# Graph attention over 4,096 nodes: Y opened three chunks ahead, U and V of a tile in turn, and the last factor applied behind the product

## The chip, the cores and the metric

One core of one Trainium2 chip. The metric is device time in microseconds, the median over executions of the same program on the same inputs; the slowest core is the only one.

## What is computed

```python
x = x + gnn(layernorm(x), in2, adj, a1, a2)
x = x + layernorm(x) @ W.T + bias

def gnn(h, in2, adj, a1, a2):            # N = M = 4096, D = 128
    e = h @ a1 + (in2 @ a2).T            # one number per pair
    e = where(e > 0, e, 0.2 * e)
    att = softmax(where(adj > 0, e, -9e15), axis=1)
    att = 0.1 * att * sum(adj, axis=1) + 0.9 * adj
    return att @ in2
```

x and adj are float32; adj holds zeros and ones.

## The kernel before

exp of a leaky sum of two terms splits: where e is positive it is a product of one factor per row and one per column, where e is negative of two others. So the kernel never forms att. For each row of x it needs three products over the 4,096 columns: U, a 0/1 mask of the edges with positive e ("plus") times in2 weighted by the first column factors; V, the mask of the other edges ("minus") times in2 weighted by the second ones; and Y, adj times in2 itself. A column of ones gives the denominators and the degree. Each weight is held as a high and a low float16 half side by side, 257 or 258 columns, so that one matmul with a 128x128 piece of mask or adjacency as its stationary operand does both.

The rows go in 16 chunks of 256, two tiles of 128 each. A product of one tile is 32 matmuls (four quarters of eight) into one accumulator; acc_u, acc_v and acc_y hold one PSUM bank per tile. One chunk is 192 matmuls. Every engine runs a queue that is written out by hand, and the work of chunk c on it is called slot c here.

- GpSimd (POOL) loads a chunk of adj in four quarters, cast to bfloat16 on the way, into one of four buffers (load_adj), works out the row factors (row_sums, factors), the weights' factor columns (factor_columns) and the norm's deviation factor (post, last_rstd).
- ScalarE (ACT) makes, per quarter, eight tests of the sign of e (sign_tests, L488) in two half buffers, then exp of the row factors, the first scaling of U (numerator, L501) and the copies out of PSUM.
- VectorE (DVE) makes plus and minus from a test and the adjacency (masks, L875 and L878), takes Y out of PSUM and adds x (linear_part, L890 to L896: y_left counts it), and joins U, V and Y (epilogue, L908 to L932: tile_left counts it). In the opening it also forms the row dots s2, their maximum by way of TensorE (L678, L680), and the low halves of the weights (low_y L1011, value_u L1020, low_u L1030, low_v L1038).
- TensorE (PE) runs the products, two transposes (turn, L620) and the linear layer (linear, L645) per chunk, and spreads s1 over partitions for the first five chunks (spread, L631). From chunk 5 on s1 goes by DRAM on SP's queue (store_s1, L284 and L288).

In the opening PE has Y of chunks 0 and 1 as soon as adjacency and weights are there, then chunk 0's masked products quarter by quarter (masked_quarter), with Y of chunk 2 between them. From slot 1 on, Y runs two chunks ahead:

```python
elif c in PAIRED:                       # slots 3 to 13
    masked_pair(acc_u, ...); turn(c - 1)
    masked_pair(acc_v, ...)
    y_pair(c + 2, (f + 2) % BUFS)
    linear(c - 1)
```

In pairs (pair, L660) the matmuls of the two tiles take turns with the same moving operand; outside them (quarter, L651) 32 matmuls go into one accumulator. A product waits per quarter for plus_ready or minus_ready, and at its start for tile_left of the chunk before; Y waits for adj_landed of each quarter and for y_left. In slots 14 and 15 there is no Y.

At the end, chunk 15's tiles are finished one by one: last_moments (L1119), POOL's last_rstd (L452, L455), last_normal (L1126), turn_tile (L807), a copy by ACT, linear_tile (L813), last_finish (L1134), and the output's DMA (L323).

## Time and profile before

| what | value |
|---|---|
| median of 3 runs | 385.27 us (384.86 to 386.11) |
| the profiled execution, its own time | 384.49 us |
| its span, first to last instruction | 382.7 us |
| mean granted clock of TensorE | 0.993 |
| busy: PE, DVE, ACT, POOL | 94%, 81%, 65%, 36% of the span |
| adjacency, 64 loads of 512 KB written | 61.1% of 16 DMA engines' span |

The profile is of one execution. Times on its timeline count from the first instruction. The 1.8 us between span and time lie outside the program's instructions.

### The profile page before, as it was taken

The page shows a single profiled execution, that of the slowest core. Times are in us where ns is not written, and L with a number is a line of the kernel's source. Part 1 is how long each engine was busy: PE and PEld are TensorE (multiplying, and loading weights), DVE is VectorE, ACT ScalarE, POOL GpSimd, SP SyncE. Part 2 cuts the span into 40 slices and gives each one's busy share as a digit, 9 for nine tenths or more (in the row PEclk, how much of TensorE's full clock was granted, in tenths as well). Part 3 has the DMA queues.
Part 4 walks back from the last instruction along what each step waited for, and adds up shares of the span by engine and source line. Part 5 has one row for each costly group of instructions (what it writes and reads, how often), then busy time and mean ns, then how long its engine had stood idle before and what let it go on. Part 6 is the DMA issues. An engine that isn't in the chain of part 4 may idle for free.

```text
span 382.7 us, 8770 instructions
## 1 busy us (share of the span) xinstructions
PE 360.1 (94%) x3195; PEld 313.7 (82%) x3195; DVE 311.0 (81%) x791; ACT 246.9 (65%) x630; POOL 136.3 (36%) x257
## 2 busy tenths in 40 slices
PE   1589999999999999999999999999999999999991
PEld 1477888888888888888888888888888888888880
DVE  5999889989978787796968778698887979889633
ACT  4798989787661947658192856839294776777010
POOL 4598041515250706144160705326070613110111
PEclk9999999999999999999999999999999999999997
DMA  7999996666668989799998988996867610010000
GB/s 254 231 214 213 223 184 143 122 141 122 143 16 163 111 125 146 63 210 18 196 77 151 120 82 188 20 221 50 184 89 118 151 29 15 0 16 16 14 15 16
DMA packets 21769, 44.12 MB, mean 115 GB/s; under 512 B 5078, under 2 KB 13020, under 8 KB 21724
## 3 DMA queue, kind: packets, MB, share of 16 engines
q0 software_dynamic: 9216, 33.56, 61.1%
q1 hardware_dynamic: 12508, 9.98, 9.4%
q8 instruction: 26, 0.43, 0.4%
q14 instruction: 19, 0.16, 0.2%
HBM read 74.97 MB, written 2.11 MB: 201 GB/s over the span
## 4 chain that ended last, share of the span: by engine, by line
PE 85%; DVE 6%; ACT 5%; issue 1%; DMA 1%; SPq 0%; POOLq 0%; POOL 0%; DVEq 0%
PE acc_y L660 23%; PE acc_v L660 22%; PE acc_u L660 22%; PE acc_u L651 6%; PE acc_v L651 6%; PE acc_y L651 4%; ACT steep L488 3%; PE small L645 2%; DVE plus L998 2%; DMA plus<-in 1%; PE turned L620 1%; ACT minus L545 1%; ACT weights_v L536 1%; ACT weights_u L530 0%; DVE plus L875 0%
## 5 line engine op out<-in xcount | busy, mean ns | idle before, releaser
L488 ACT ACTIVATE steep<-s_bc,steep_s 128x256 bf16<-128x256 f32 x512 | 209.2, 497 | 80.8 <-DMA s_bc<-s_rows 74.8
L660 PE MATMUL acc_y<-weights_y,adj_all 128*128 128x257 f16 x896 | 103.7, 275 | 2.0 <-DVE lin L896 1.3
L875 DVE TENSOR_TENSOR plus<-adj_all,steep 128x2048 bf16<-128x2048 bf16 x64 | 78.5, 1226 | 27.1 <-ACT steep L488 27.1
L660 PEld LDWEIGHTS acc_y<-weights_y,adj_all 128*128 128x128 bf16 x896 | 87.5, 98 | 15.6 <-DVE lin L896 1.6
L660 PE MATMUL acc_v<-weights_v,minus 128*128 128x258 f16 x832 | 95.2, 273 | 0.0
L660 PE MATMUL acc_u<-weights_u,plus 128*128 128x258 f16 x816 | 93.3, 273 | 0.0
L660 PEld LDWEIGHTS acc_v<-weights_v,minus 128*128 128x128 bf16 x832 | 80.8, 97 | 11.2
L660 PEld LDWEIGHTS acc_u<-weights_u,plus 128*128 128x128 bf16 x816 | 79.1, 97 | 11.1 <-DVE post_st L932 0.2
L878 DVE TENSOR_TENSOR minus<-adj_all,plus 128x2048 bf16<-128x2048 bf16 x64 | 78.4, 1225 | 2.2
L394 POOL TENSOR_SCALAR post_var<-post_mv 128x2 f32<-128x2 f32 x15 | 3.2, 215 | 178.4 <-DVE post_mv L939 178.4
L352 POOL DMA_DIRECT2D adj_all<-adj x64 | 36.2, 584 | 6.6 <-DMA plus<-in 4.6
L501 ACT ACTIVATE num<-acc_u,ac 128x129 f32<-128x129 f32 x32 | 10.3, 363 | 28.3 <-PE acc_u L660 15.3
L651 PE MATMUL acc_u<-weights_u,plus 128*128 128x258 f16 x208 | 24.6, 273 | 0.5 <-DVE post_st L932 0.5
L651 PEld LDWEIGHTS acc_u<-weights_u,plus 128*128 128x128 bf16 x208 | 20.2, 97 | 3.7 <-DVE post_st L932 0.8
L913 DVE SCALAR_TENSOR_TENSOR num<-acc_v,ac,num 128x129 f32<-128x129 f32 x32 | 11.3, 353 | 14.6 <-PE acc_v L660 7.8
L651 PE MATMUL acc_v<-weights_v,minus 128*128 128x258 f16 x192 | 22.5, 273 | 0.0
L651 PEld LDWEIGHTS acc_v<-weights_v,minus 128*128 128x128 bf16 x192 | 18.7, 97 | 2.7
L404 POOL TENSOR_TENSOR late<-x,bias_bc 128x128 f32<-128x128 f32 x30 | 13.5, 467 | 7.5 <-DVE late L960 7.5
L651 PE MATMUL acc_y<-weights_y,adj_all 128*128 128x257 f16 x128 | 15.0, 273 | 0.0
L651 PEld LDWEIGHTS acc_y<-weights_y,adj_all 128*128 128x128 bf16 x128 | 12.5, 98 | 1.8
L362 POOL TENSOR_TENSOR pre_rstd<-pre_var,neg_half 128x2 f32<-128x2 f32 x16 | 12.3, 772 | 1.3
L928 DVE SCALAR_TENSOR_TENSOR x<-num,zc,lin 128x128 f32<-128x128 f32 x32 | 11.3, 352 | 1.4 <-DVE zc L925 0.3
(99 smaller groups left out, 301.8 us busy)
## 6 DMA issues: line engine op xcount, KB each, us to landing
adj_all<-adj POOLq DMA_DIRECT2D x64, 512.0 KB, 14.0
x_pre<-x SPq DMA_DIRECT2D x16, 128.0 KB, 10.6
plus<-in SPq DMA_DIRECT2D x4, 512.0 KB, 5.6
x_res<-x SPq DMA_DIRECT2D x16, 128.0 KB, 11.3
out<-late SPq DMA_DIRECT2D x15, 128.0 KB, 4.1
s_bc<-s_rows SPq DMA_DIRECT2D x11, 128.0 KB, 8.5
s_rows<-pre_s SPq DMA_DIRECT2D x11, 1.0 KB
out<-late SPq DMA_DIRECT2D x2, 64.0 KB, 2.3
```

Source lines behind the costliest of these rows:

```text
L352: nc.gpsimd.dma_start(adj_b[n % BUFS][:, q * QJ:(q + 1) * QJ, :].rearrange("p a b -> p (a b)"), adj[n, q]).then_inc(adj_landed[n % BUFS][q ...
L362: nc.gpsimd.tensor_tensor(pre_rstd[b][:, :], pre_var[:, :], neg_half[:, :], ALU.pow).then_inc(pre_pool, 1)
L404: last_add = nc.gpsimd.tensor_tensor(x1_bias[:, t, :], x1[b][:, t, :], bias_bc[:, :], ALU.add)
L488: ins = nc.scalar.activation(steep[:, h, k, :], s1_bc[b][:, :], ACT.Relu, bias=steep_s2[:, jt:jt + 1], scale=STEEP)
L501: nc.scalar.activation(num[t][:, :], acc_u[t][:, 0:WC], ACT.Copy, scale=ac[b][:, 0, t:t + 1]).then_inc(num_ready, 1)
L645: ins = nc.tensor.matmul(ffn_ps[:, cols(t)], xn_t[:, cols(t)], wt_sb[:, :], start=True, stop=True)
L651: ins = nc.tensor.matmul(acc[:, 0:width], left[:, jt, cols(t)], right[:, jt, :, :].rearrange("p a b -> p (a b)")[:, 0:width], start=(jt == ...
L660: ends[t] = nc.tensor.matmul(acc[t][:, 0:width], left[:, jt, cols(t)], right[:, jt, :, :].rearrange("p a b -> p (a b)")[:, 0:width], start ...
L875: nc.vector.tensor_tensor(plus[b][:, qs, :], adj_b[f][:, qs, :], steep[:, q % 2, :, :], ALU.is_gt).then_inc(plus_ready, 1)
L878: nc.vector.tensor_tensor(minus[b][:, qs, :], adj_b[f][:, qs, :], plus[b][:, qs, :], ALU.subtract).then_inc(minus_ready, 1)
L913: nc.vector.scalar_tensor_tensor(out=num[t][:, :], in0=acc_v[t][:, 0:WC], scalar=ac[b][:, 2, t:t + 1], in1=num2[t][:, :], op0=ALU.mult, op ...
L928: nc.vector.scalar_tensor_tensor(out=x1[b][:, t, :], in0=num2[t][:, 0:D], scalar=zc[t][:, 2:3], in1=lin2[b][t][:, :], op0=ALU.mult, op1=AL ...
```

## The change

- **Y three chunks ahead.** AHEAD = 3 replaces the distance of two. The opening's Y now takes in chunk 3, behind chunk 0's last masked quarter. Slots 1 to 11 do Y of chunks 4 to 14, slot 13 that of chunk 15, slots 12, 14 and 15 none (y_chunk). linear_part(2) moves ahead in DVE's slot 0, lin2 and deg get a third buffer, and the first sum is written over x_res, so x_res is loaded four chunks ahead of its slot, when y_left shows it free (load_res).
- **The opening's order.** low_y(0) stands behind the first quarter of s2, Y's first quarter ahead of the maximum's two matmuls, 12 and 6 matmuls on ident and ones (warm) around spread(0, 0). Adjacency's first quarter is issued alone ahead of row_sums; x_pre[1] and both x_res wait on SP for low_y(0). ACT tests the signs of quarter 1 ahead of its exp of bd, DVE makes value_u two quarters ahead, and the masked products and Y quarters interleave differently.
- **U and V in turn.** From slot 2 on each tile has both(): per quarter the 16 matmuls of U and V alternate. Tile 1 of the last chunk stays as it was. PAIRED is gone; DVE's order is masks 0, 1, epilogue of tile 0, masks 2, 3, epilogue of tile 1 in all these slots, and turn(c-1) follows both tiles.
- **The end.** last_centre subtracts the mean alone; last_finish multiplies the product by the deviation factor. Tile 1's product goes to acc_y[1].

```diff
-PAIRED = range(3, CHUNKS - 2)
+AHEAD = 3
@@
+        last_ps = [small[:, 0:P], acc_y[1][:, 0:P]]
@@
+        def y_chunk(c):
+            if c == CHUNKS - 3:
+                return CHUNKS - 1
+            return c + AHEAD if c + AHEAD < CHUNKS - 1 else None
@@ sync
+            def load_res(n, b):
+                sp.wait_ge(y_left, 2 * n - 2)
+                sp.dma_start(x_res[b][:, :, :], x[n]).then_inc(xres_landed[b], 16)
...
+            sp.wait_ge(wy_ready, 1)
             sp.dma_start(x_pre[1][:, :, :], x[1]).then_inc(xpre_landed[1], 16)
...
             store_s1(0, 0)
+            load_res(2, 0)
             store_s1(1, 1)
+            load_res(3, 1)
...
-                if c + 2 < CHUNKS:
-                    sp.wait_ge(y_left, 2 * c + 2)
-                    sp.dma_start(x_res[b][:, :, :], x[c + 2]).then_inc(xres_landed[b], 16)
...
+                if c + 4 < CHUNKS:
+                    load_res(c + 4, b)
@@ gpsimd
-            load_adj(0, (0, 1))
+            load_adj(0, (0,))
             row_sums(0, 0)
-            load_adj(0, (2, 3))
+            load_adj(0, (1, 2, 3))
@@ scalar
             sign_tests(0, 0, 0)
+            act.wait_ge(s2_signs, 2)
+            sign_tests(0, 1, 0)
             act.wait_ge(bd_arg_ready, 2)
...
-                    [0, 1, "first", "second", 2, "copies", 3] if c in PAIRED else \
                     [0, 1, "first", 2, 3, "second", "copies"] if ahead(c, 1) else \
@@ tensor
+            def both(t, b, c):
                 for q in range(QUARTERS):
+                    pe.wait_ge(plus_ready, 4 * c + q + 1)
+                    pe.wait_ge(minus_ready, 4 * c + q + 1)
+                    for jt in range(q * QJ, (q + 1) * QJ):
+                        last_u = nc.tensor.matmul(acc_u[t][:, 0:2 * WC], plus[b][:, jt, cols(t)],
...
+                        last_v = nc.tensor.matmul(acc_v[t][:, 0:2 * WC], minus[b][:, jt, cols(t)],
...
+            def warm(count):
+                for _ in range(count):
+                    nc.tensor.matmul(acc_v[0][:, 0:P], ident[:, :], ones[:, :], start=True, stop=True)
...
-                    masked_pair(acc_u, plus[b], w_u, plus_ready, u_done, c)
...
-                    masked_pair(acc_v, minus[b], w_v, minus_ready, tile_done, c)
-                    y_pair(c + 2, (f + 2) % BUFS)
-                    linear(c - 1)
...
+                else:
+                    for t in range(TILES):
+                        pe.wait_ge(tile_left, 2 * c + t - 1)
+                        both(t, b, c)
...
+                if y_chunk(c) is not None:
+                    y_pair(y_chunk(c), y_chunk(c) % BUFS)
                 linear(c - 1)
@@ vector
-                                               in1=lin[t][:, :], op0=ALU.mult,
+                                               in1=x_res[b][:, t, :], op0=ALU.mult,
...
+                if not inner(c):
+                    dve.wait_ge(u_low, QUARTERS)
+                    dve.wait_ge(v_low, QUARTERS)
+                    masks(1, 0, 1, 1)
+                    for t in range(TILES):
+                        linear_part(2, t, 0)
...
-                nc.vector.tensor_scalar(xn[:, t, :], x1[b][:, t, :], post_mv[:, t, 0:1],
-                                        post_rstd[:, t:t + 1], ALU.subtract, ALU.mult).then_inc(xn_ready, 1)
+                nc.vector.tensor_scalar(xn[:, t, :], x1[b][:, t, :], post_mv[:, t, 0:1], None,
+                                        ALU.subtract).then_inc(xn_ready, 1)
...
-                nc.vector.tensor_tensor(o_buf[b][:, cols(t)], ffn_ps[:, cols(t)], x1_bias[:, t, :],
-                                        ALU.add).then_inc(out_ready, 1)
+                dve.wait_ge(post_pool, 2 * n + 2 * t + 2)
+                nc.vector.scalar_tensor_tensor(out=o_buf[b][:, cols(t)], in0=last_ps[t],
+                                               scalar=post_rstd[:, t:t + 1], in1=x1_bias[:, t, :],
+                                               op0=ALU.mult, op1=ALU.add).then_inc(out_ready, 1)
```

How the rows move at three places follows; line numbers of the changed kernel differ from those of before. First TensorE's queue at the start of the program, before:

```order
L675 MATMUL turned<-late,ones 128x256 [waits a_landed,consts_ready]
L631 MATMUL small<-ident,pre_s_0 128x128 [waits pre_pool]
L631 MATMUL small<-ident,pre_s_0 128x128
L678 MATMUL acc_v<-ident,s_max 1x128 [waits smax_ready]
L680 MATMUL acc_v<-top,ones 128x1 [waits top_ready]
L660 MATMUL acc_y<-weights_y,adj_all 128x257 [waits adj_landed0_0,wy_ready]
L660 MATMUL acc_y<-weights_y,adj_all 128x257 x15
L660 MATMUL acc_y<-weights_y,adj_all 128x257 [waits adj_landed0_1,wy_ready]
```

and changed:

```order
L744 MATMUL turned<-late,ones 128x256 [waits a_landed,consts_ready]
L739 MATMUL acc_v<-ones,ident 128x128 x12
L642 MATMUL small<-ident,pre_s_0 128x128 [waits pre_pool]
L642 MATMUL small<-ident,pre_s_0 128x128
L739 MATMUL acc_v<-ones,ident 128x128 x6
L671 MATMUL acc_y<-weights_y,adj_all 128x257 [waits adj_landed0_0,wy_ready]
L671 MATMUL acc_y<-weights_y,adj_all 128x257 x15
L751 MATMUL acc_v<-ident,s_max 1x128 [waits smax_ready]
L753 MATMUL acc_v<-top,ones 128x1 [waits top_ready]
L671 MATMUL acc_y<-weights_y,adj_all 128x257 [waits adj_landed0_1,wy_ready]
```

Y's first quarter (L671) now stands ahead of the two matmuls on the maximum of s2, and 18 warm ones stand around the spread.

Second TensorE's queue around chunk 0's last masked quarter, up to chunk 1's first product; acc_u and acc_v mark the masked products, acc_y Y, whose wait names buffer and quarter (adj_landed2_1: chunk 2, quarter 1). Before:

```order
L660 MATMUL acc_u<-weights_u,plus 128x258 [waits u_low,plus_ready]
L660 MATMUL acc_u<-weights_u,plus 128x258 x15
L660 MATMUL acc_v<-weights_v,minus 128x258 [waits v_low,minus_ready]
L660 MATMUL acc_v<-weights_v,minus 128x258 x15
L660 MATMUL acc_y<-weights_y,adj_all 128x257 [waits adj_landed2_2]
L660 MATMUL acc_y<-weights_y,adj_all 128x257 x15
L660 MATMUL acc_y<-weights_y,adj_all 128x257 [waits adj_landed2_3]
L660 MATMUL acc_y<-weights_y,adj_all 128x257 x15
L631 MATMUL small<-ident,pre_s_0 128x128 [waits s1_ready,pre_pool]
L631 MATMUL small<-ident,pre_s_0 128x128
L651 MATMUL acc_u<-weights_u,plus 128x258 [waits tile_left,plus_ready]
```

and changed:

```order
L671 MATMUL acc_v<-weights_v,minus 128x258 x15
L671 MATMUL acc_y<-weights_y,adj_all 128x257 [waits adj_landed3_0,y_left]
L671 MATMUL acc_y<-weights_y,adj_all 128x257 x15
L671 MATMUL acc_y<-weights_y,adj_all 128x257 [waits adj_landed3_1]
L671 MATMUL acc_y<-weights_y,adj_all 128x257 x15
L671 MATMUL acc_y<-weights_y,adj_all 128x257 [waits adj_landed3_2]
L671 MATMUL acc_y<-weights_y,adj_all 128x257 x15
L671 MATMUL acc_y<-weights_y,adj_all 128x257 [waits adj_landed3_3]
L671 MATMUL acc_y<-weights_y,adj_all 128x257 x15
L642 MATMUL small<-ident,pre_s_0 128x128 [waits s1_ready,pre_pool]
L642 MATMUL small<-ident,pre_s_0 128x128
L662 MATMUL acc_u<-weights_u,plus 128x258 [waits tile_left,plus_ready]
```

The first row is the end of that masked quarter's V. Y of chunk 2 is now whole ahead of the masked quarter, and Y of chunk 3 stands behind it, ahead of the spread and of chunk 1.

Third VectorE's queue at the end of the program, chunk 15's tile 1, before:

```order
L932 BN_STATS post_st<-x_1 128x6 [waits epi_step]
L1119 BN_AGGR post_mv<-post_st 128x2 [waits tile_left]
L1134 TENSOR_TENSOR late<-small,late 128x128 [waits out_stored1,x1b_ready,ffn_done]
L1126 TENSOR_SCALAR late<-x_1,post_mv,post_rstd 128x128 [waits post_moments,post_pool]
L1134 TENSOR_TENSOR late<-small,late 128x128 [waits x1b_ready,ffn_done]
```

and changed:

```order
L941 BN_STATS post_st<-x_1 128x6 [waits epi_step]
L1131 BN_AGGR post_mv<-post_st 128x2 [waits tile_left]
L1137 TENSOR_SCALAR late<-x_1,post_mv 128x128 [waits post_moments]
L1146 SCALAR_TENSOR_TENSOR late<-small,post_rstd,late 128x128 [waits out_stored1,post_pool,x1b_ready,ffn_done]
L1146 SCALAR_TENSOR_TENSOR late<-acc_y,post_rstd,late 128x128 [waits post_pool,x1b_ready,ffn_done]
```

The normalisation (L1126) stood between the two output steps and waited for POOL's factor; now the centring (L1137) stands ahead of both, and both output steps wait for the factor.

## Rows read from the trace of the kernel before

**Rows 1.** The page, its part 1, and a row of its part 6 (KB each, us from issue to landing).
```profile
PE 360.1 (94%) x3195; PEld 313.7 (82%) x3195; DVE 311.0 (81%) x791; ACT 246.9 (65%) x630; POOL 136.3 (36%) x257
...
s_bc<-s_rows SPq DMA_DIRECT2D x11, 128.0 KB, 8.5
```

**Rows 2.** The chain that ended last, in a slot of the middle: start us, us, what.
```profile
233.03 7.08 PE acc_u L660 x64
...
247.42 7.09 PE acc_y L660 x64
...
254.96 1.11 PE acc_u L660 x10
```

**Rows 3.** Timeline of PE, opening: start us, us, engine, line, operation, tiles, [idle before, releaser].
```profile
15.21 8.93 PE L660 MATMUL acc_y<-weights_y,adj_all 128*128 128x257 f16 x64
25.46 5.49 PE L660 MATMUL acc_y<-weights_y,adj_all 128*128 128x257 f16 x48 [1.32 <-DVE lin L896]
31.60 1.95 PE L660 MATMUL acc_y<-weights_y,adj_all 128*128 128x257 f16 x16 [0.64 <-DMA adj_all<-adj]
...
55.53 1.06 PE L651 MATMUL acc_u<-weights_u,plus 128*128 128x258 f16 x8
57.10 1.07 PE L651 MATMUL acc_u<-weights_u,plus 128*128 128x258 f16 x8 [0.52 <-DVE post_st L932]
```

**Rows 4.** Windows, 15 to 50 us: length, busy per engine, clock granted, DMA share, GB/s.
```profile
15.00:50.00 35.00, 33.03 (x281) 27.89 (x281) 32.66 (x55) 31.95 (x79) 20.80 (x28) 1.00 1.06 216
```

**Rows 5.** Adjacency loads by line, those issued 11.2 to 11.7 and 35.9 to 37.6 us.
```profile
L352 POOL DMA_DIRECT2D adj_all<-adj x2: 537/537/537, 11.2 to 11.7; - x2
...
DMA to landing us min/median/max: 17.7/18.8/19.8
...
L352 POOL DMA_DIRECT2D adj_all<-adj x4: 550/561/658, 35.9 to 37.6; - x4
...
DMA to landing us min/median/max: 8.3/11.6/14.9
```

**Rows 6.** Timeline of DVE, opening.
```profile
38.35 1.22 DVE L1020 SCALAR_TENSOR_TENSOR minus<-plus,bd 128x1024 f32<-128x1024 f32 x1
39.49 1.22 DVE L875 TENSOR_TENSOR plus<-adj_all,steep 128x2048 bf16<-128x2048 bf16 x1
```

**Rows 7.** Timeline of ACT, opening, and under it of POOL.
```profile
15.93 0.26 ACT L554 ACTIVATE bd<-bd_arg 128x64 f32<-128x64 f32 x1 [1.22 <-DVE bd_arg L1053]
...
23.17 1.11 POOL L423 TENSOR_SCALAR weights_u<-b_rest 128x32 f16<-128x32 f32 x1
```

**Rows 8.** The chain in slot 14, one accumulator at a time.
```profile
342.66 3.58 PE acc_u L651 x32
```

**Rows 9.** One slot of the middle: its window, and the timeline of SP's queue in it.
```profile
232.87:254.79 21.92, 21.92 (x200) 19.31 (x198) 17.44 (x45) 13.86 (x36) 8.57 (x15) 1.00 0.94 117
...
238.03 0.40 SPq L284 DMA_DIRECT2D s_rows<-pre_s  x1
246.48 0.34 SPq L288 DMA_DIRECT2D s_bc<-s_rows  x1
```

**Rows 10.** Timeline of the end.
```profile
372.87 0.38 PE L813 MATMUL small<-wt_sb,late 128*128 128x128 f32 x2
...
375.32 0.18 DVE L1119 BATCH_NORM_AGGREGATE post_mv<-post_st 128x2 f32<-128x6 f32 x1
...
376.61 0.35 DVE L1126 TENSOR_SCALAR late<-x,post_mv,post_rstd 128x128 f32<-128x128 f32 x1 [0.88 <-POOL post_rstd L455]
...
377.83 0.80 PE L813 MATMUL small<-wt_sb,late 128*128 128x128 f32 x2 [0.37 <-ACT late L604]
```

**Rows 11.** Windows, 377 to 378 us.
```profile
377.00:378.00 1.00, 0.62 (x2) 0.33 (x3) 0.00 (x0) 0.28 (x1) 0.00 (x0) 0.54 0.00 0
```

**Rows 12.** Windows of Y's line, 15.2 to 24.2 us: PE and PEld busy, clock, DMA.
```profile
15.20:18.70 3.50, 3.49 (x17) 2.46 (x18) 1.00 1.06 213
18.70:24.20 5.50, 5.44 (x49) 4.52 (x47) 1.00 1.07 215
```

More of the change, by code:

```diff
@@ L760, in slot @@
                     pe.wait_ge(tile_left, 2 * c - 1)
[L761 to L762 removed]
+                    both(0, b, c)
                     turn(c - 1)
```

155 lines of the change are left out of this document (67 added, 88 removed).

## The prediction

> **What bounds the kernel now.** I read the page first, then the chain of waits, then the start and the end of the timeline. The page says TensorE: PE is busy for 94% of the span [rows 1]. The chain in order of time shows how: of one chunk U takes 7.08 us, Y 7.09 and V as much, and from one chunk's U to the next one's it is 21.93, the rest being the transposes and the linear part; nothing lies between the pieces [rows 2]. From 57.10 us to the end of V of chunk 15 every slot is like that. An edit between those times gains only where it makes matmuls cheaper, and loses if it opens a gap. What else is to be had lies ahead of 57.10 and behind 373.
>
> Ahead of it the timeline of PE dates the stops: chunk 0's Y begins at 15.21 and is through at 24.1, chunk 1's Y begins at 25.46 behind DVE's linear part, and its last quarter at 31.60 behind its DMA; then PE works on until it has done eight matmuls of chunk 1's U (55.53 plus 8 times 0.111, so 56.4), and stands until chunk 0's epilogue lets it go on at 57.10 [rows 3]. The first stretch is paced by DMA, whose share is 1.06 from 15 to 50 us [rows 4]. The last two quarters of chunk 1 were issued at 11.2 and 11.7 and landed 17.7 and 19.8 us later, at 28.9 and 31.5; the four of chunk 3 from 44.2 to 52.5 [rows 5]. So a quarter comes each 2.6 to 2.8 us, and Y of a quarter costs PE 1.77 (a quarter of 7.09). An earlier start of PE is by itself no gain. What counts is when chunk 1's third quarter is through, and that nothing stops PE from then on.
>
> **The opening.** Y's first quarter moves ahead of the two matmuls on the maximum of s2, since low_y(0) now stands behind the first quarter of row dots. DVE's work is the same, but s2_max comes one weight step, 1.1 us [rows 6], later. Adjacency's first quarter is loaded ahead of the rest, and three x tiles behind it. All those bytes still pass before chunk 1's third quarter, and one x_res load more: 128 KB, about 0.6 us at the 216 GB/s of [rows 4]. Were DMA no bound, PE would be through with chunk 0's Y some 0.8 us before the present 24.1, DVE's linear part would take 1.3, and three quarters 5.3: 30.0. I take the present landing, 28.9 + 1.8 = 30.7, between 30.0 and 31.3.
>
> There PE goes on with chunk 0's first masked quarter, where it waited for chunk 1's last one until 31.6: **0.9 us**. Behind it stands the same work as before, and Y of chunk 3, 7.1 us taken out of slot 1 and put between the last masked quarter of chunk 0 and chunk 1. That covers chunk 0's epilogue, which ended the stop from 56.4 to 57.1: **0.7 us**. Does anything become late instead? PE would run from 30.7 to about 61.7 without a stop: four masked quarters of 3.5, nine of Y at 1.8, two spreads of 0.45. DVE then needs four times two low parts, a value and two masks, with 1.14 for a weight step and 2.4 for a pair of masks [rows 6], two linear parts of 1.2 and the row sums of 1.4: some 27 us from value_u(0) at 19.2, so near 47 where PE asks at 50.5. Tightest is quarter 1: DVE has two values to 21.5, quarter 0's share with a linear part and the row sums to 30.8, then two low parts and plus to 34.4; PE asks at 30.7 + 3.5 + 1.8 = 36.0. ACT gets a sign test of 3.3 us ahead of its exp of bd. It sat idle there for 1.2 us [rows 7], and bd's argument is itself 1.1 us later, so bd comes at about 18.2, 2 us later. ACT gains that back, since value_u(0) and (1) are ready when it asks. POOL's factor columns were done at 24.3, 8 us behind bd [rows 7], and move to about 26.3, still before 30.7. Chunk 3's adjacency is issued some 2 us later than at 35.9, while DMA is still busy with chunk 2, and so lands by 52.5 as now, ahead of its Y at 54 to 61. The 18 warm matmuls stand before 15.21, and cost at most the 0.80 us of a slow fp32 one each [rows 10] where PE waits for data anyway; the spread of s1 among them is not read before ACT has made all of W's high halves.
>
> **The middle.** For U and V of one tile in turn I take the pair's price. 64 matmuls in pairs take 7.09 [rows 2], 110.7 ns each; 32 into one accumulator take 3.58, 111.8 [rows 8]. Both forms of alternation change the accumulator each time; that the moving operand changes too is shown by no row. Bounds: 110.7, and 111.8 or more. Six groups of 64 (Y of chunk 4, U and V of chunks 2 and 14, one tile of chunk 15) leave the dearer form, 12 times 0.035: **0.4 us**. At 111.8 the 1,728 matmuls of both() would cost 1.1 ns each, 1.9 us. The Trainium skill (TensorE: Matmul & The Clock Gate, Back-to-back issue gap) gives the spacing at full clock by columns alone, N/2.4 + 2.5 ns, or 110.0 for 258 columns in any order; by it this term would be nothing and the sum 0.4 less. The rows show a difference between the orders, and the sum goes by them.
>
> Slots 12 and 14 have no Y and last 14.9 us; slot 13 has chunk 15's. Into such a slot DVE's and ACT's work for the next chunk must fit, 17.4 and 13.9 us of a full slot [rows 9]. If DVE starts as slot 12 starts, its last mask for chunk 13 ends near 16.5, and PE asks for it at 14.9 + 5.3 = 20.2. On SP the x_res load now waits for linear_part(c+2), ahead of the output and of s1's row; that part stands first in DVE's slot, so the row, stored 5 us into a slot [rows 9], is not later. I cost the middle's waits at nothing, with 3.7 us of cover.
>
> **The end.** The last tile's chain goes moments at 375.32, POOL's factor, normalisation at 376.61, transpose, copy, product at 377.83, output [rows 10]. Now the centring follows the moments at about 375.55: **1.0 us** less, the last step being 0.06 dearer with its third operand. POOL's factor, ready at 376.6, is off the path, as the output step starts at 377.6. Further, the same product took 0.38 for the tile before and 0.80 here: the granted clock was 1.00 and fell to 0.50 at about 377.1 [rows 10, 11], after PE had stood since 373. A microsecond earlier much of transpose and product misses that: 0 to 0.6, I take **0.3 us**.
>
> **Sum.** 0.9 + 0.7 + 0.4 + 1.0 + 0.3 = 3.3 us. The profiled execution took 384.49, which gives 381.2; the median of the runs shown is 385.27, 0.8 above it, and I set the forecast against that: 385.27 - 3.3 = **382.0 us**.
>
> **The rivals.** (a) *Y's first quarter holds up the maximum.* If adjacency's first quarter lands only at 14.5, and its 16 matmuls run as chunk 0's first did (17 in 3.5 us, 206 ns each [rows 12]), the maximum is transposed at 17.8 instead of before 15.5, and DVE is 2.4 late from low_y(2) on. Against 1.6 of cover at quarter 1 that costs 0.8, and at worst half a microsecond more: 382.0 + 1.3 = 383.3. For it: that rate is in the rows. Against it: warm matmuls now stand before that quarter, and fewer bytes. Chance 0.17.
>
> (b) *Half pace in the DMA-paced opening; slower.* PE now works in pieces of 1.8 us from 13 us on. At 206 ns a quarter lasts 3.3 us, longer than its DMA: from 16.6 three quarters to 26.5, DVE 1.3, three more to 37.7 instead of 30.7. That is 385.27 + 7.0 - 3.3 = 389.0. Each slow quarter costs 1.2, and it decides for slower from the fourth on. Against it: before, the 49 matmuls from 18.7 to 24.2 ran at 112 ns [rows 12] and the rest no slower, though PE stood at 24.1 and at 31; the granted clock reads 1.00 in both stretches of those rows, so the pace alone tells them apart. Chance 0.07. The Trainium skill speaks for it: matmul bursts that wait for DMA each time can find the clock lowered each time (same page, HAM oscillation). In its case the wait is longer than the burst, here it is shorter.
>
> (c) *Alternating operands cost a nanosecond.* At 111.8 ns, 382.0 + 0.4 + 1.9 = 384.3. Chance 0.07. (d) *Chunk 15's row of s1 is late.* Its chain starts in slot 13, behind a DVE that slot 12 has put 4 us back, and takes 8.5 us to store [rows 9] and 8.5 to land [rows 1]; slot 14 is short, and beyond 4 us late each microsecond is paid. The last adjacency load is in slot 11, so I expect the row to land sooner, as slot 14 starts. Chance 0.07, for 382 to 387.
>
> **How the numbers follow.** The forecast has 0.62. Its own bounds are a gain of 1.3 (opening at 31.3, no help from the clock, part of the alternation's price) and of 4.6 (30.0, all of the clock's), so 380.7 to 384.0. With (a), (c) and half a microsecond for the scatter of runs the range is 380.1 to 384.7. Faster by over 0.3%, 1.2 us, about what a measurement of this kernel tells from no change: the forecast, (a), and part of (c) and (d), 0.84. Within: 0.08. Slower: 0.08, (b) and the end of (d).
>
> **What would show it.** Chunk 1's third quarter of Y ends near 30.7 and PE has no wait from there to the end of V; chunk 1's U begins near 61.7; a block of both(), 128 matmuls, takes 14.17; V ends 2 us earlier than at 373.1, and from there to the end of the span it is 8.3 us instead of 9.6. It is wrong if PE waits for masks or an epilogue behind slot 1, if two matmuls of both() in turn take over 222 ns, or if chunk 1's third quarter is through later than 31.6.

## The result: 0.9 us faster where 3.3 were forecast

| | before | changed |
|---|---|---|
| median of 7 runs each | 385.26 us | 384.37 us (383.75 to 385.12) |
| ratio, 95% interval | | 0.9976 (0.9964 to 0.9987) |
| the profiled execution | 384.49 us | 384.71 us |
| its span | 382.7 us | 382.9 us |

The gain is 0.24% and lies inside what the prediction called no change. The range (380.1 to 384.7) held the time near its upper end; the forecast of 382.0 missed by 2.4 us, and the gain is under a third of the forecast one. The two profiled executions differ by 0.2 us the other way; experiment 5 shows how both can be.

The page of the changed kernel, its first lines, against [rows 1]:

```profile
span 382.9 us, 8936 instructions
...
PE 361.9 (95%) x3231; PEld 317.2 (83%) x3231; DVE 312.1 (81%) x791; ACT 248.3 (65%) x630; POOL 129.0 (34%) x257
```

PE is as busy as before. The timeline of PE in the opening answers to [rows 3] (start us, us, what, [idle before, releaser]):

```profile
13.90 1.93 PE L671 MATMUL acc_y<-weights_y,adj_all 128*128 128x257 f16 x16 [2.64 <-DMA adj_all<-adj]
15.67 0.27 PE L751 MATMUL acc_v<-ident,s_max 128*1 128x128 f32 x1
...
17.18 1.93 PE L671 MATMUL acc_y<-weights_y,adj_all 128*128 128x257 f16 x16 [0.49 <-DMA adj_all<-adj]
20.00 1.93 PE L671 MATMUL acc_y<-weights_y,adj_all 128*128 128x257 f16 x16 [0.89 <-DMA adj_all<-adj]
22.95 1.93 PE L671 MATMUL acc_y<-weights_y,adj_all 128*128 128x257 f16 x16 [1.01 <-DMA adj_all<-adj]
26.21 3.72 PE L671 MATMUL acc_y<-weights_y,adj_all 128*128 128x257 f16 x32 [1.33 <-DVE lin L905]
31.07 1.94 PE L671 MATMUL acc_y<-weights_y,adj_all 128*128 128x257 f16 x16 [1.14 <-DMA adj_all<-adj]
32.85 1.93 PE L671 MATMUL acc_u<-weights_u,plus 128*128 128x258 f16 x16
...
56.32 7.25 PE L671 MATMUL acc_y<-weights_y,adj_all 128*128 128x257 f16 x64
```

PE starts 1.3 us earlier, and waits for DMA five times where it did once. Chunk 1's third quarter begins at 31.07 and is through at 32.85, where 30.7 was forecast. From there PE has no stop until slot 12. The adjacency loads that it waited for, issued at 11.3 and 11.8, against [rows 5]:

```profile
L364 POOL DMA_DIRECT2D adj_all<-adj x2: 537/537/537, 11.3 to 11.8; - x2
...
DMA to landing us min/median/max: 16.4/17.8/19.2
```

The later of the two is the quarter in question: 11.84 + 19.2 = 31.0, where before it landed at 28.9. Four x tiles are now issued from 9.1 to 10.5 us on SP, behind the adjacency's first quarter; the fourth stands behind the other three in the queue and is held back with them. In the kernel before the four were issued from 3.5 to 5.4 us.

```profile
9.13 0.33 SPq L305 DMA_DIRECT2D x_pre<-x  x1
9.50 0.91 SPq L307 DMA_DIRECT2D x_res<-x  x2
10.46 0.65 SPq L309 DMA_DIRECT2D x_pre<-x  x1
```

In the middle a block of both() looks like this in PE's timeline (its first and its last rows, and what follows it):

```profile
86.24 0.27 PE L688 MATMUL acc_u<-weights_u,plus 128*128 128x258 f16 x1
86.35 0.27 PE L691 MATMUL acc_v<-weights_v,minus 128*128 128x258 f16 x1
...
100.23 0.27 PE L691 MATMUL acc_v<-weights_v,minus 128*128 128x258 f16 x1
100.34 0.61 PE L642 MATMUL small<-ident,pre_s 128*128 128x128 f32 x4
```

128 matmuls take 100.34 - 86.24 = 14.10 us. From start to start, averaged over all such blocks of the trace, one costs 110.1 ns, against 110.8 in the pairs and 111.8 in one accumulator of the kernel before [rows 2, 8]. The chain shows it as well: Y of one chunk and Y of the next are 21.85 us apart, where a slot took 21.93 before:

```profile
101.16 7.09 PE acc_y L671 x64
123.01 7.09 PE acc_y L671 x64
```

The waits of PE between 35 and 370 us are one row (total, times, longest):

```profile
PE small L656 <- ACT late L529: 0.9, 2, 0.5
```

These are in slots 12 and 14. The linear part needs the transposes after ACT has copied them out of PSUM. Elsewhere PE does Y meanwhile; without Y it has to wait for the copy. From one chunk's linear part to the next it is 15.39 us in these slots, where a full slot without its Y is 21.85 - 7.09 = 14.76; slot 13 between them takes 21.95. The loss is 0.63 + 0.63 + 0.10 = 1.36 us.

The end, against [rows 10]:

```profile
375.96 0.29 DVE L1137 TENSOR_SCALAR late<-x,post_mv 128x128 f32<-128x128 f32 x1
...
376.30 0.33 PE L814 MATMUL turned<-ident,late 128*128 128x128 f32 x1 [2.63 <-DVE late L1137]
376.42 0.58 POOL L467 TENSOR_TENSOR post_rstd<-post_var,neg_half 128x1 f32<-128x1 f32 x1
...
376.99 0.49 PE L822 MATMUL acc_y<-wt_sb,late 128*128 128x128 f32 x2 [0.37 <-ACT late L615]
377.52 0.35 DVE L1146 SCALAR_TENSOR_TENSOR late<-acc_y,post_rstd,late 128x128 f32<-128x128 f32 x1 [1.02 <-PE acc_y L822]
```

The centring no longer waits for POOL, and the product takes 0.49 instead of 0.80, as the granted clock fell only at 378.2 here. The last output is written 4.69 us after the last V matmul starts (373.18); in the kernel before it was 6.19. And yet the span ends 9.75 us after that matmul, where it was 9.94. The line of the program's own closing instructions says why (operation: duration, first and last start us):

```profile
L45 POOLq DRAIN  x1: 5304/5304/5304, 377.4 to 377.4; - x1
...
L45 SPq DRAIN  x1: 7/7/7, 381.2 to 381.2; - x1
L45 PEldq DRAIN  x1: 73/73/73, 381.4 to 381.4; - x1
L45 SPq EVENT_SEMAPHORE  x1: 17/17/17, 382.9 to 382.9; - x1
```

SP has seen the last output stored at 381.2, PE is done at 381.4, and the end comes at 382.9: POOL's closing DRAIN lasts 5.30 us, begins when POOL's last work is done (377.4), and ends at 382.7. In the kernel before it began at 376.95 and ended at 382.26, when SP and PE were just ready too (PE at 382.47). The chain of waits does not show this, since such an instruction does not count as busy.

**The ledger, profile to profile.** Chunk 1's first masked matmul comes at 63.85, that is 56.76 without chunk 3's Y, against 57.10 - 0.89 = 56.21 before (the end of the stop less the eight matmuls done ahead of it): **+0.55** for the opening, made of +1.25 (32.85 against 31.60) and of -0.7 for the stop that is gone. Slots 12 to 14 **+1.36**. The alternation **-1.5** (the rest: V's last matmul starts at 373.18, before at 372.76). Worked out it is the same: 1,728 matmuls of both() by 0.65 ns are 1.1, and 0.4 comes from the groups that no longer run in one accumulator. The end **-0.19**. Together +0.2, as the spans say.

### The profile page after: what moved, and what is told of

Same layout as the page of the kernel before. It is cut to its first block, busy times and chain, and to the rows that moved or that the text cites. A ratio compares the mean times of both kernels' runs of the same rounds, so it can differ in the third digit from the quotient of the medians.

```text
span 382.9 us, 8936 instructions
## 1 busy us (share of the span) xinstructions
PE 361.9 (95%) x3231; PEld 317.2 (83%) x3231; DVE 312.1 (81%) x791; ACT 248.3 (65%) x630; POOL 129.0 (34%) x257
## 4 chain that ended last, share of the span: by engine, by line
PE 89%; DMA 5%; POOL 2%; issue 1%; DVE 1%; ACT 0%; POOLq 0%; DVEq 0%
PE acc_y L671 27%; PE acc_u L688 25%; PE acc_v L691 25%; DMA adj_all<-adj 5%; PE acc_v L671 4%; PE acc_u L671 3%; PE small L656 2%; PE acc_u L662 1%; PE acc_v L662 1%; POOL adj_all L364 1%; PE turned L631 1%; PE small L642 0%; POOL pre_s L383 0%; POOL pre_rstd L374 0%; ACT late L529 0%
## 5 line engine op out<-in xcount | busy, mean ns | idle before, releaser
L691 PE MATMUL acc_v<-weights_v,minus 128*128 128x258 f16 x864 | 191.0, 272 | 0.0
L688 PE MATMUL acc_u<-weights_u,plus 128*128 128x258 f16 x864 | 191.0, 273 | 0.0
L671 PE MATMUL acc_y<-weights_y,adj_all 128*128 128x257 f16 x1024 | 117.0, 273 | 7.5 <-DMA adj_all<-adj 6.2
L671 PEld LDWEIGHTS acc_y<-weights_y,adj_all 128*128 128x128 bf16 x1024 | 99.0, 97 | 22.4 <-issue 4.6
L688 PEld LDWEIGHTS acc_u<-weights_u,plus 128*128 128x128 bf16 x864 | 83.5, 97 | 11.6
L691 PEld LDWEIGHTS acc_v<-weights_v,minus 128*128 128x128 bf16 x864 | 84.0, 97 | 11.0
L899 DVE SCALAR_TENSOR_TENSOR x_res<-acc_y,x_res 128x128 f32<-128x128 f32 x32 | 9.1, 286 | 21.3 <-issue 17.4
L922 DVE SCALAR_TENSOR_TENSOR num<-acc_v,ac,num 128x129 f32<-128x129 f32 x32 | 11.3, 353 | 5.7 <-PE acc_v L662 3.0
L671 PE MATMUL acc_v<-weights_v,minus 128*128 128x258 f16 x128 | 15.5, 273 | 0.0
L671 PEld LDWEIGHTS acc_v<-weights_v,minus 128*128 128x128 bf16 x128 | 12.4, 97 | 1.8
L671 PE MATMUL acc_u<-weights_u,plus 128*128 128x258 f16 x112 | 13.5, 272 | 0.0
L391 POOL TENSOR_SCALAR pre_h<-pre_s,g_col 128x2 f32<-128x2 f32 x16 | 12.9, 804 | 0.7 <-POOL pre_s L383 0.6
L956 DVE TENSOR_SCALAR late<-x,post_mv,post_rstd 128x128 f32<-128x128 f32 x30 | 11.5, 425 | 1.9 <-POOL post_rstd L409 1.8
L371 POOL TENSOR_SCALAR pre_var<-pre_mv 128x2 f32<-128x2 f32 x16 | 3.5, 219 | 27.2 <-DVE pre_mv L869 27.2
L395 POOL TENSOR_SCALAR ac_arg<-pre_h 128x2 f32<-128x2 f32 x16 | 11.4, 713 | 3.0 <-POOL pre_h L391 3.0
```

The costliest lines, as they stand in the source:

```text
L391: nc.gpsimd.tensor_scalar(pre_h[:, :], pre_s1[b][:, :], g_col[:, 0:1], None, ALU.add).then_inc(pre_pool, 1)
L395: nc.gpsimd.tensor_scalar(ac_arg[b][:, 0, :], pre_h[:, :], 1.0 - SLOPE, 0.0, ALU.mult, ALU.min).then_inc(pre_pool, 1)
L671: ends[t] = nc.tensor.matmul(acc[t][:, 0:width], left[:, jt, cols(t)], right[:, jt, :, :].rearrange("p a b -> p (a b)")[:, 0:width], start ...
L688: last_u = nc.tensor.matmul(acc_u[t][:, 0:2 * WC], plus[b][:, jt, cols(t)], w_u[:, jt, :, :].rearrange("p a b -> p (a b)"), start=(jt == 0 ...
L691: last_v = nc.tensor.matmul(acc_v[t][:, 0:2 * WC], minus[b][:, jt, cols(t)], w_v[:, jt, :, :].rearrange("p a b -> p (a b)"), start=(jt == ...
L956: ins = nc.vector.tensor_scalar(xn[:, t, :], x1[b][:, t, :], post_mv[:, t, 0:1], post_rstd[:, t:t + 1], ALU.subtract, ALU.mult)
```

## The experiments

Each was timed beside the kernel before on the same chip. Ratios are to the kernel before, with their 95% intervals.

**1. Is it the x tiles?** *x_early*: the changed kernel, and x tiles loaded at once.

```diff
-            sp.wait_ge(wy_ready, 1)
             sp.dma_start(x_pre[1][:, :, :], x[1]).then_inc(xpre_landed[1], 16)
```

> Theory 1 (the x tiles that were put behind low_y(0) took DMA time from adjacency): chunk 1's third quarter lands at about 29.9 us instead of 31.0, the span is 1.1 shorter than the changed kernel's, time near 383.3. Rival (adjacency is late because its quarters 1 to 3 are issued at 9.1 instead of 6.9): it still lands at 31.0, time 384.4.

384.58 us, ratio 0.9972 (0.9944 to 1.0), and not 383.3. The quarter was issued at 11.8 as in the changed kernel and landed at 28.8, 2.2 us earlier than there and 1.1 earlier than expected. That speaks for the x tiles as the cause and against the later issue. But PE got to the first masked quarter only 0.25 earlier, at 32.60:

```profile
14.72 2.78 PE L670 MATMUL acc_y<-weights_y,adj_all 128*128 128x257 f16 x16 [3.47 <-DMA adj_all<-adj]
17.29 0.42 PE L750 MATMUL acc_v<-ident,s_max 128*1 128x128 f32 x1
...
27.27 5.49 PE L670 MATMUL acc_y<-weights_y,adj_all 128*128 128x257 f16 x48 [1.32 <-DVE lin L904]
32.60 1.93 PE L670 MATMUL acc_u<-weights_u,plus 128*128 128x258 f16 x16
```

Its windows from 14.7 us on (length, busy per engine, clock granted, DMA share, GB/s):

```profile
14.70:17.40 2.70, 2.67 (x17) 1.95 (x17) 0.93 (x1) 2.70 (x8) 0.00 (x0) 0.67 1.04 210
17.40:22.00 4.60, 4.23 (x20) 2.89 (x19) 3.54 (x7) 3.16 (x11) 2.18 (x3) 0.50 1.06 214
```

With x ahead, adjacency's first quarter lands at 14.7, and behind a wait of 3.5 us the first quarter of Y takes 2.78 instead of 1.93. It stands ahead of the maximum, which is transposed at 17.29 instead of 15.67, and all that hangs on it is later: chunk 0's Y is through at 25.9 us. This is rival (a) of the prediction; it took back what the earlier landing had given. The granted clock was 0.50, its level of 1.2 GHz, from 17.4 to 22. The Trainium skill (TensorE: Matmul & The Clock Gate, HAM oscillation) says that bursts which wait for DMA can find the clock lowered each time. The trace agrees here, behind a wait of 3.47 us. It does not for the waits of 0.5 to 1.1 in the changed kernel, whose bursts ran at 111 ns, nor for its first wait of 2.64.

*x_early_res2* also moved load_res(2) behind store_s1(1, 1).

> Theory 1, with the x_res load of chunk 2 taken out of the same stretch too: third quarter of chunk 1 at about 29.0, as in the kernel before; PE through with it at 30.8; time near 382.4. Rival (late issue): 31.0 and 384.4.

384.74 us, 0.9979 (0.9963 to 0.9995), where 382.4 was expected. The quarter landed at 29.1, as expected, but the first masked quarter stood at 32.55. The one x_res load is worth nothing that can be seen.

**2. Y's first quarter behind the maximum.** *open_y_after*: x_early_res2, and

```diff
-            pe.wait_ge(wy_ready, 1)
-            y_quarter(0, 0)
             pe.wait_ge(smax_ready, 1)
...
-            for q in range(1, QUARTERS):
+            for q in range(QUARTERS):
```

> The changed kernel with its x loads early, x_res of chunk 2 late, and Y's first quarter back behind the two matmuls on the maximum of s2. Theory 4 (with the x loads early, the first adjacency quarter lands at 14.5, its Y runs at half pace and holds up the maximum, and DVE is late for chunk 0's linear part): the maximum is transposed at about 14.5, chunk 1's Y starts near 25.3 instead of 27.2, and chunk 0's first masked product near 30.8 instead of 32.6: 1.8 us less than with Y's first quarter ahead, time near 382.6. Rival (DVE's longer list of work bounds it): chunk 1's Y stays at 27 and the time at 384.4.

384.57 us, ratio 1.0 (0.9977 to 1.0024). The expectation of 382.6 fell, and with it that of an earlier chunk 1: its Y began at 27.39. DVE has the maximum 1.3 us later than in the kernel before (14.39 against 13.06) whatever PE does, as low_y(0) stands ahead of three quarters of row dots. So Y of chunk 0 began at 16.55 instead of 15.21, and it took 9.5 us instead of 8.9, at a low clock again (length, busy per engine, clock granted, DMA share, GB/s):

```profile
14.00:20.00 6.00, 4.34 (x20) 3.00 (x21) 5.26 (x14) 5.97 (x18) 1.46 (x2) 0.53 1.08 215
```

**3. Warm matmuls.** *no_warm* leaves out warm(12) and warm(6).

> Changed kernel without its 18 warm matmuls. Theory (they buy Y's first quarter of chunk 0 its full pace, and that quarter holds up the maximum): that quarter takes 3.5 us instead of 1.9, the maximum is transposed near 17.3 instead of 15.7, chunk 1's Y starts 1 to 1.5 us later than 26.2, chunk 0's first masked matmul is at 33 to 34, and the time 0 to 1 us more. Rival (they buy nothing, the pace at that place is what it is): all within 0.2 us of the changed kernel.

384.06 us, 0.9971 (0.9957 to 0.9984), and so the same as with them. The first quarter of its Y, the maximum, and chunk 1's third quarter of Y:

```profile
14.16 3.23 PE L671 MATMUL acc_y<-weights_y,adj_all 128*128 128x257 f16 x16 [3.65 <-DMA adj_all<-adj]
17.23 0.27 PE L749 MATMUL acc_v<-ident,s_max 128*1 128x128 f32 x1
...
30.52 1.95 PE L671 MATMUL acc_y<-weights_y,adj_all 128*128 128x257 f16 x16 [0.34 <-DMA adj_all<-adj]
```

Without them the quarter runs at half pace and the maximum is 1.5 us later, as the theory said. But chunk 1's Y was only 0.25 later (26.46), its third quarter landed at 30.5 in this execution, and chunk 0's first masked matmul came at 32.30, not at 33 to 34. The pace that they buy is hidden behind the landing.

They bring something else. Over all kernels here that have them, the mean granted clock was under 0.99 in 48 of 79 executions, and over the variants without them in none of 45 (before_both, which stops PE in each slot, left aside). In x_early and open_y_after the clock fell to 0.50 during chunk 0's Y, after the warm matmuls and a pause. The medians show no cost of it in the changed opening. But experiments 1 and 2 kept the warm matmuls, so their late chunk 1 is not due to DVE's order alone.

**4. The opening of the kernel before, with Y of chunk 3 in it.** *open_old* is the changed kernel with the old order of each queue up to chunk 1's third quarter of Y: the x tiles load at once again, and ACT's order is the old one too (both left out below).

```diff
-            load_adj(0, (0,))
+            load_adj(0, (0, 1))
...
-            warm(12)
...
-            warm(6)
-            pe.wait_ge(wy_ready, 1)
-            y_quarter(0, 0)
...
-                    low_y(0)
...
-            low_y(1)
+            low_y(0)
             dve.wait_ge(smax_turned, 1)
...
-            value_u(1)
+            low_y(3)
```

> Changed kernel with the opening's orders of the kernel before on every queue (x tiles loaded at once, low_y(0) behind the maximum, no warm matmuls, Y's first quarter behind the maximum's matmuls, ACT's and DVE's old order), but with what lies behind chunk 1's third quarter of Y as in the changed kernel: chunk 0's masked quarter ahead of chunk 1's fourth of Y, and chunk 3's Y in the opening. Theory (what spoils the opening is the earlier low_y(0) and the later x loads, not Y three chunks ahead): PE through with Y of chunk 0 at 24.1 and of chunk 1's third quarter at 30.7 to 31.0, chunk 0's first masked matmul there instead of at 32.85; no stop before slot 12; 1.9 us less than the changed kernel, 382.5. Rival (DVE's work bounds the opening whichever order): PE then waits for masks of chunk 0's quarters 1 to 3 for 1 us or more, and the time is 383.5 to 384.5.

383.4 us, 0.9957 (0.9945 to 0.997). Its timeline:

```profile
15.17 8.67 PE L669 MATMUL acc_y<-weights_y,adj_all 128*128 128x257 f16 x64
25.28 5.76 PE L669 MATMUL acc_y<-weights_y,adj_all 128*128 128x257 f16 x48 [1.44 <-DVE lin L899]
30.88 1.94 PE L669 MATMUL acc_u<-weights_u,plus 128*128 128x258 f16 x16
```

Chunk 1's third quarter is through at 30.88, where the prediction had 30.7, and no mask or factor is late: DVE has the slack that the prediction gave it. V's last matmul starts at 371.21, 1.97 earlier than in the changed kernel. The rival, that DVE's work bounds the opening in any order, is out by the trace. The time is not what its theory gave: 382.5 was expected, and the median of five executions is 383.4. It is 0.7 us less than the changed kernel (0.9957 against 0.9976), with intervals that overlap, so the medians alone do not show the 2 us of the profiles.

**5. How much an opening scatters.** Three kernels of this study have the opening of the kernel before unchanged. This is before_tail's (below), against [rows 3]:

```profile
15.33 9.99 PE L661 MATMUL acc_y<-weights_y,adj_all 128*128 128x257 f16 x64
26.65 5.49 PE L661 MATMUL acc_y<-weights_y,adj_all 128*128 128x257 f16 x48 [1.32 <-DVE lin L899]
...
58.31 1.07 PE L652 MATMUL acc_u<-weights_u,plus 128*128 128x258 f16 x8 [0.53 <-DVE post_st L935]
```

Chunk 0's Y took 9.99 us where the profiled execution of the kernel before took 8.93, and the stop in slot 1 ended at 58.31 instead of 57.10. In before_both2 it was 10.10 and 58.39. Chunk 1's first masked matmul came at 56.73, 56.37 and (before_both) 56.61, against 55.53. So in three of four executions of that opening chunk 1 began 0.8 to 1.2 us later, and the prediction rested on the fourth: its 384.49 lies 0.8 under the median. Four executions of the changed opening put chunk 0's first masked matmul at 32.85, 32.74, 33.26 and 31.30.

Counted as in the ledger, with the stop and without chunk 3's Y, chunk 1 began at 56.21, 57.42, 56.61 (no stop there) and 57.50 with the old opening, 56.9 on average, and at 56.76, 56.66, 57.18 and 55.22 with the changed one, 56.5 on average. By the averages the opening is a gain of 0.5 and not a loss of 0.55. Four executions that spread over 1.3 and 2.0 us do not show a gain of that size, but with it the ledger comes to -0.8: that is how the medians can differ by -0.9 and the profiles by +0.2.

**6. The alternation alone.** *before_both*: the kernel before with both() in slots 3 to 13, the orders of ACT and DVE kept.

```diff
                     pe.wait_ge(tile_left, 2 * c)
-                    masked_pair(acc_u, plus[b], w_u, plus_ready, u_done, c)
+                    for t in range(TILES):
+                        both(t, b, c)
...
                     turn(c - 1)
-                    masked_pair(acc_v, minus[b], w_v, minus_ready, tile_done, c)
```

> The kernel before, with U and V of a tile in turn in slots 3 to 13 and nothing else. Theory 2 (alternating U and V costs 110.1 ns a matmul where pairs cost 110.8): 1,408 matmuls, 0.9 to 1.0 us less, time 384.3. Rival (the difference is only in how ends are modelled): 385.3. If the epilogue that now starts per tile opened a stop of PE: above 385.3.

429.55 us, 1.115 (1.1126 to 1.1175). The stop that the expectation names last has come, and far larger than a price could show. First PE's waits (total, times, longest), then a row of ACT and one of DVE:

```profile
PE acc_u L702 <- DVE post_st L946: 30.6, 10, 3.3
...
115.89 0.37 ACT L501 ACTIVATE num<-acc_u,ac 128x129 f32<-128x129 f32 x1 [6.68 <-PE acc_u L702]
...
119.54 1.23 DVE L889 TENSOR_TENSOR plus<-adj_all,steep 128x2048 bf16<-128x2048 bf16 x1 [9.13 <-ACT steep L488]
```

Tile by tile, U of tile 1 is ready only with V of tile 1, half a block of both() later than U of tile 0. ACT's old order has the scaling of tile 1's U ahead of the sign tests of quarter 2. So these tests come late, DVE waits 9.1 us for them with its masks, and both epilogues stand behind those masks. The next chunk's first product waits for both. *before_both2* adds the changed orders of ACT and DVE in these slots, epilogue of tile 0 between masks 1 and 2. It also lets each tile's product wait for its own tile's epilogue alone; which of these was needed was not tried apart.

```diff
-                    [0, 1, "first", "second", 2, "copies", 3] if c in PAIRED else \
...
+                    for t in range(TILES):
+                        pe.wait_ge(tile_left, 2 * c + t - 1)
+                        both(t, b, c)
...
-                    [0, 1, 2, "first", "second", 3] if c in PAIRED else \
```

> The kernel before with U and V in turn in slots 3 to 13, and with the orders of VectorE and ScalarE of the changed kernel in these slots (the epilogue of tile 0 between masks 1 and 2, that of tile 1 last). Theory 2: no stop of PE in these slots, 128 matmuls in 14.1 instead of 14.2 us, 0.9 to 1.0 us less than before. Rival (no difference in what a matmul costs): 385.4. If the 44 us of the run without these orders come back, they are not due to the orders.

384.4 us, 0.9982 (0.997 to 0.9995): 0.7 us less. The slots with both() take 21.85 us and none of them has a stop. So the lower price does not hang on the rest of the change.

**7. Slots 12 and 14.** *after_turn* puts the transposes between the two tiles there, and ACT's copy ahead of its last sign tests.

```diff
                     for t in range(TILES):
                         pe.wait_ge(tile_left, 2 * c + t - 1)
                         both(t, b, c)
+                        if t == 0 and y_chunk(c) is None:
+                            turn(c - 1)
...
-                    turn(c - 1)
+                    if y_chunk(c) is not None:
+                        turn(c - 1)
```

> The changed kernel with the transposes of chunk c-1 between the two tiles in the two slots without Y, and ScalarE's copy ahead of its last sign tests there. Theory 5 (in slots 12 and 14 the chain transpose, copy, linear part stands open, 0.7 us each): both stops gone, 1.4 us less than the changed kernel, time 383.0. Rival (the time comes back later, in the end's waits): 384.4.

384.23 us, 0.9977 (0.9962 to 0.9993), no gain over the changed kernel where 1.4 us were expected. The waits in slots 12 and 14 are gone (14.76 from one linear part to the next, not 15.39), and a new one stands in slot 15:

```profile
PE turned L632 <- DVE late L960: 0.9, 1, 0.9
```

Of the 1.36 us won, 1.0 came back, as the rival said (slot 15's linear part comes 12.61 after the last one, not 11.61): PE reaches chunk 14's transposes before DVE has their operand ready.

**8. The end alone.** *before_tail* is the kernel before with the changed end (last_centre, last_finish, two PSUM tiles).

> The kernel before with the end of the changed one alone. Theory 3 (the program ends with a 5.3 us drain of GpSimd that begins behind its last instruction, so an earlier output gains nothing): the last VectorE step is 1.0 to 1.5 us earlier behind V's end, but the span is at most 0.3 shorter, time 385.0. Rival (the output chain ends the program): 384.0.

384.78 us, 0.9983 (0.997 to 0.9996): 0.7 us less, with an interval that reaches from 0.2 to 1.2. Its last output comes 4.69 us after V's last matmul starts, as in the changed kernel, and the span ends 9.75 after it, behind POOL's DRAIN (378.17 to 383.48). That is 0.2 less than before, as expected. *after_tail_dve* takes POOL out of the last tile: ACT makes the root, DVE the reciprocal and the sum with the bias.

```diff
-            last_bias(last, 1, last % 2)
-            last_rstd(last, 1)
...
+                    nc.scalar.activation(std_col[:, 0:1], post_mv[:, 1, 1:2], ACT.Sqrt,
+                                         bias=eps_col[:, 0:1]).then_inc(std_ready, 1)
...
+                nc.vector.tensor_tensor(x1_bias[:, 1, :], x1[b][:, 1, :], bias_bc[:, :], ALU.add)\
+                    .then_inc(x1b_ready, 1)
+                dve.wait_ge(std_ready, 1)
+                nc.vector.reciprocal(post_rstd[:, 1:2], std_col[:, 0:1]).then_inc(post_pool, 2)
```

> The changed kernel with the last tile's deviation on ScalarE (a square root) and VectorE (its reciprocal) and its bias sum on VectorE, so that GpSimd ends some 5 us earlier. Theory 3 (GpSimd's 5.3 us drain ends the program, 9.75 us behind the last V matmul's start): now the output's DMA ends it, some 8.5 us behind that matmul, 1.2 us less, time 383.2. Rival (the drain's end depends on the other engines): 384.4.

383.61 us, 0.9957 (0.9935 to 0.998), by the ratios 0.7 less than the changed kernel, again with intervals that overlap. The closing instructions:

```profile
L45 POOLq DRAIN  x1: 5304/5304/5304, 372.4 to 372.4; - x1
...
L45 SPq DRAIN  x1: 7/7/7, 382.1 to 382.1; - x1
L45 PEldq DRAIN  x1: 73/73/73, 382.2 to 382.2; - x1
L45 SPq EVENT_SEMAPHORE  x1: 17/17/17, 382.5 to 382.5; - x1
```

The DRAIN is as long, but ends at 377.7, and the end follows the last output's DMA: 382.52 is 8.45 after V's last matmul starts (374.07), against 9.75. The forecast of 8.3 counts from V's end at 373.1; from the start of its last matmul it is 8.6.

**9. All repairs.** *best_late_x*: after_tail_dve and after_turn, the changed opening kept.

> Changed kernel, opening as it is, with after_tail_dve and after_turn together (chunk 14's transposes in slot 15 where they were). Theory (separate places): 384.4 less 1.2 less 0.4, 382.8. Rival (the wait in slot 15 grows with the tail's order): 383.3 or more.

383.81 us, 0.9981 (0.9967 to 0.9995), a miss: 382.8 was expected, and it came out as the rival said, with a wait of 2.0 us at chunk 14's transposes in its profile. Its opening, the same program as the changed kernel's, was the early one of the four: chunk 1's third quarter landed at 29.4, though the x tiles were late. And that in spite of a low clock, behind a wait of 2.1 us. The last 48 matmuls of chunk 0's Y, and a window in them:

```profile
16.90 7.57 PE L679 MATMUL acc_y<-weights_y,adj_all 128*128 128x257 f16 x48
...
15.00:21.00 6.00, 5.63 (x27) 3.75 (x26) 4.77 (x9) 5.47 (x17) 2.74 (x3) 0.50 1.06 226
```

*best2*: open_old with both repairs, and in slot 15 chunk 14's transposes behind tile 1's U, its linear part behind V's first quarter.

```diff
-                    turn(c - 1)
                     pe.wait_ge(tile_left, 2 * c)
                     product(acc_u[1], plus[b], w_u, 1, plus_ready, c).then_inc(u_done, 1)
-                    linear(c - 1)
+                    turn(c - 1)
                     for q in range(QUARTERS - 1):
                         quarter(acc_v[1], minus[b], w_v, 1, q)
+                        if q == 0:
+                            linear(c - 1)
```

> open_old with the two other repairs: the last tile's deviation on ACT and DVE with POOL finished early (after_tail_dve), and slots 12 and 14 with the transposes between the tiles (after_turn), where now slot 15 has chunk 14's transposes behind tile 1's U, so that their operand may be a microsecond later. Theory (the three places are separate): 1.9 of the opening, 1.1 to 1.3 of POOL's end, 1.3 of slots 12 and 14 with slot 15: 380.0 to 380.8. Rival (they share DVE's time in the last slots, and a wait comes back in slot 15 or behind V): 381.5 to 382.5.

**381.08 us** (380.72 to 381.79, four executions), ratio 0.9903 (0.9888 to 0.9917): 3.7 us faster than the kernel before, 2.8 by the ratios than the changed one. It lies between the theory's 380.0 to 380.8 and the rival's 381.5 to 382.5. PE has no wait from 35 to 370 us, V's last matmul starts at 370.10, and the span ends 8.76 later. Its page:

```profile
span 378.9 us, 8866 instructions
...
PE 358.1 (95%) x3195; PEld 313.3 (83%) x3195; DVE 312.2 (82%) x793; ACT 250.1 (66%) x633; POOL 133.8 (35%) x255
```

From the changed kernel's profile it is 4.0 us: 1.60 of the opening (31.25 against 32.85), 1.48 between there and V (the 1.36 of slots 12 to 14 and no wait in 15), 1.0 of the end. The end gave 0.3 less than in after_tail_dve, as the clock had fallen before the last product, which took 0.79 and not 0.49. In the profiles the parts add up once the wait in slot 15 is gone.

## Why the prediction missed

**The opening (0.9 forecast).** The step that failed is "all those bytes still pass before chunk 1's third quarter", and the value taken from it, the present landing of 28.9. The order on the queues mattered. Four x tiles, not the three that the prediction counts, had gone ahead of the adjacency and now went in among it, and the quarter landed at 31.0, 30.9, 31.4 and 29.4 in the four executions of the changed opening. With the x tiles early it landed at 28.8, 29.1 and 29.4 in the three kernels of experiments 1 and 2. That is one half of the cause.

The other half lies ahead of it. In these three kernels PE was through with chunk 1's third quarter only at 32.6 to 32.7, wherever Y's first quarter stood, and no longer for DMA. Chunk 0's Y was through at 25.9 to 26.1, where the prediction had "some 0.8 us before the present 24.1". In open_y_after 1.3 of the 2.0 us behind 24.1 come from the later maximum, DVE's order, and 0.6 from the slower pace of chunk 0's Y. The prediction saw the first as 1.1 us and lost it in its 0.8. In the other two the slow first quarter stood ahead of the maximum as well. How much of the slow pace is due to the warm matmuls was not tried with the x tiles early. open_old takes back all of the new opening at once and shows that Y three chunks ahead and the masked quarter ahead of chunk 1's last give what was forecast, at 30.88; best2 has 31.25. Rival (a) was real in x_early and no_warm. In the changed kernel's profile it did not show: its first quarter ran at full pace.

**The stop in slot 1 (0.7).** Gone as forecast. With the old opening it ended 1.2 us later in two other executions, and in one there was none. The prediction set the sum against the median, but drew its terms from an execution 0.8 below it, and did not ask where that 0.8 lay.

**The middle (0.4).** That alternation is cheaper than one accumulator was right, but the term was nearly four times too small: 110.1 ns for both() and not the pair's price, 1.5 us in all. The row on pairs was taken for alternation as such. In both() the moving operand alternates too, and by the starts in the trace only the step from V to the next U is cheaper, 109.4 ns, while that from U to V takes 110.8 like a pair. Why one step and not the other, no run tells. The Trainium skill (TensorE: Matmul & The Clock Gate, Back-to-back issue gap) puts the gap of a matmul by itself at N/2.4 + 2.5 ns, by which an estimate for 258 columns is 110.0. both() agrees with it on average, the pairs at 110.8 and the single accumulator at 111.8 do not. Rival (c), 111.8 for both(), is out.

**Slots 12 and 14 (nothing forecast).** The step "I cost the middle's waits at nothing" looked for late masks, and these were in time. It left out that Y covered the turn from the transposes through ACT to the linear part. That costs 1.36 us, nearly the whole gain of the alternation.

**The end (1.0 + 0.3).** The work did shorten as forecast, by 1.5 us to the last output. The clock's part of it is luck of the execution: with the changed end the last product took 0.49 us in five profiles and 0.79 to 0.80 in six. The step that failed is that the end follows the last output. POOL's closing DRAIN was nearly as late as the rest before the change, and took over. What was left is 0.2 by the span; after_tail_dve gives the rest, 1.3 in its profile.

Rival (b), half pace throughout, did not come, though chunk 0's Y ran at the low clock in some executions. Nor did (d), chunk 15's row.

## What to carry to other kernels

Before moving work ahead, ask of every piece that is taken out of a stage what it covered there, small turns through another engine too, and on each DMA queue what the moved loads now stand in front of and what is held back behind them. A term that comes from one profiled execution needs that execution's place among the runs; if it is 0.8 us off the median, find where. Look at each engine's closing instructions before shortening a tail: the end belongs to the last of them.

## What the runs showed of the hardware

- GpSimd's closing DRAIN takes 5.30 us in every kernel of this study and begins some 0.4 to 0.6 us behind GpSimd's last work; those of the other engines take 0.01 to 0.08. The changed kernel ended 5.9 us after GpSimd's last work (377.00), and before_tail 5.9 us after its own.
- At 257 or 258 columns and full clock a matmul cost 110.1 ns on average in both(), where accumulator and moving operand alternate, 110.8 in pairs, where only the accumulator does, and 111.8 in one accumulator. In both() the step from U to V took 110.8 and that from V to U 109.4.
- With the same program, how long the opening's matmuls run at half pace varies from one execution to the next: with the old order, started at 15.2 to 15.3, Y of chunk 0 took 8.67, 8.93 and 9.26 us, but also 9.99 and 10.10. Matmuls ahead of it don't settle it: with 18 warm ones before, its first quarter took 1.93 us in three executions and 2.55 in a fourth. The 18 warm ones came with a later fall of the clock to 0.50 in best_late_x (15 to 21 us, behind a wait of 2.1), x_early and open_y_after, and not in the changed kernel's own profile, behind a wait of 2.6. What tips it was not tried. The Trainium skill (TensorE: Matmul & The Clock Gate, What's actually happening) says that the same kernel can have more or fewer slow matmuls at its start from one run to the next; these rows agree.
